# A fused adaLN block on one core: queue orders rearranged within eight slots, three steps of the routing order moved from VectorE to GpSimd

## The chip, the core and the metric

The kernel runs on 1 core of one Trainium2 chip. The metric is the device time of one execution in microseconds (us), the median of several runs. The kernel is written in Bass: each engine (TensorE = PE, VectorE = DVE, ScalarE = ACT, GpSimd = POOL, SyncE = SP) has its own instruction list, written out by hand, and engines wait for each other only by semaphores.

## What is computed

Sixteen sequences of 256 tokens, width 256, pass through one transformer block whose layer norms are modulated by a condition vector. Attention has 16 heads of width 16; the feed-forward part has 8 experts of width 512, mixed with top-p weights (cumulative probability 0.9).

```python
h = _layernorm(x) * (1 + ca) + sa
x = x + ga * attention(h)
h = _layernorm(x) * (1 + cb) + sb
probs = softmax(h @ router_w.T)
w = _top_p_weights(probs, 0.9)     # keep experts in falling order until the sum passes 0.9
out = 0
for e in range(8):
    y = (silu(h @ gate_w[e].T) * (h @ up_w[e].T)) @ down_w[e].T
    out = out + y * w[:, e:e+1]
x = x + gb * out
```

`_top_p_weights` is made without a sort: for each expert the kernel adds the probabilities of all experts that stand before it in falling order (ties by index) and keeps the expert where that sum is at most 0.9.

## The kernel before

**Stage one** takes one batch (a sequence of 256 tokens) into flight per iteration; 21 iterations, n = -1 to 19, run as a software pipeline. Iterations -1 to 5 and 14 to 19 are written out, 6 to 13 are a hardware loop of four passes with two iterations each (`run_stage_one`, L266). Iteration q works on several batches at once: it projects q, k and v of batch q, takes the score maxima and the exponentials of batches q-1 and q-2, the output projection and the second layer norm of b2 = q-2, the router and the first two ("early") experts of b3 = q-3, and the rest of these experts of b4 = q-4. All matmuls are split into two float16 parts, so a product is three matmuls (`product`, L1184).

An iteration is divided into **eight slots**. In each slot PE does, for one head pair, transposed scores for the exponentials (`scores_transposed`, L1243) and scores for the maxima (`scores`, L1226), then one piece of the early experts' gate and up product (`gate_up_piece`, L1191, 12 matmuls into bank 5); between these stand the jobs that come once in an iteration: the q product after slot 0's piece, the k product after slot 1's, the router (L1365), the v product and the output projection after slot 5's, the two `early_down` products of each expert. The bodies called `iteration(q)` of the five engines set the order; nothing is scheduled by a program.

Each piece goes through a chain: PE writes bank 5, ACT takes a tanh (`tanh_piece`, L590), DVE two steps (`gated_piece`, L941: L947 makes `th_e`, L952 makes `hf_e`), ACT the float16 high part (`hidden_high`, L598), POOL the low part (`hidden_low`, L476). PE's next piece waits for `hf_e` (semaphore `hfe_ready`), since bank 5 holds one piece.

```python
exponentials(q, 1); ...q32, qh...; tanh_piece(q, 1); hidden_high(q, 1)     # ACT, order of a slot
exponentials(q, 2); ...k32, kh...; tanh_piece(q, 2); hidden_high(q, 2)
```

PSUM banks 6 and 7 are shared in turn. Bank 6 holds the q product, then the second expert's down product of b4 (`second_down`), the v product, the first expert's down product. Bank 7 holds the transposed second norm, the k product, then, in its last 16 columns (`ROUTE`, L58), the router's logits, the transposed maxima, the output projection, the transposed first norm. So the router waits until ACT has taken the k product out of bank 7 (L695, `k32_ready`):

```python
if q.real:
    wait(pe, s["k32_ready"], 2 * (q.n + 1))
```

and the v product waits until DVE has added the second expert's share from bank 6 (`second_share`, L955, `acc_ready`), which stands on DVE behind the maxima of slot 5.

The routing on DVE is cut into steps spread over the slots: `route_logits` (slot 2), `route_sum` (slot 4), `route_probabilities` (slot 5: L911 makes `rp`), `route_order` (slot 6: L917 and L918 compare, L920 masks the ties), `route_join` (slot 7, L926), then `route_weigh` (L930), `route_cumulate` (L934) and `route_weights` (L938).

**Stage two** (`run_stage_two`, L276) does the six other experts over all tokens, and the last product with the gate and the residual.

Of the kernel before, what the change touches and what calls it, by code (L numbers as in the profile page):

```python
# [25 lines left out]
P = 128  # L26
# [31 lines left out]
ROUTE = 512 - TT * E  # L58
# [25 lines left out]
def adaln_block(nc, x, wqkv_t, bqkv_p, wo_t, b_o, router_t, gate_t, up_t, down_t, c_t, wmod, out):  # L84
    with ExitStack() as ctx:
# [349 lines left out]
        def _(pool):  # L435
# [40 lines left out]
            def hidden_low(c, slot):  # L476

                a, i = piece_of(c, slot)
                if a.real:
                    wait(pool, s["hideh_ready"], CHUNKS * a.n + i + 1)  # L480
                    pool.tensor_tensor(hid_el[:, i // IJ, i % IJ, :], hf_e[:, i % 2, :], hid_eh[:, i // IJ, i % IJ, :],  # L481
                                       ALU.subtract).then_inc(s["hidel_ready"], 1)

            def iteration(q):
                ahead, b2, b3 = q.at(1), q.at(-2), q.at(-3)

                hidden_low(q, 0)
                divided(b2, 0)
# [9 lines left out]
                hidden_low(q, 1)  # L498

                if ahead.real:  # L500
                    inverse_deviation(mv1, ve1, rs1, nb1, 1, ahead.n)
                if q.real:
# [12 lines left out]
                hidden_low(q, 5)  # L515

                if b2.real:
                    wait(pool, s["proj_ready"], b2.n + 1)
                    wait(pool, s["ga_in"], 16 * (b2.n + 1))
                    pool.tensor_tensor(proj[:, :, :], proj[:, :, :], ga_bc[:, :].unsqueeze(1).to_broadcast([P, TT, D]),  # L520
                                       ALU.mult).then_inc(s["gated_ready"], 1)
                    wait(pool, s["gated_ready"], b2.n + 1)
                    wait(pool, xr_in[b2.par], 16 * (b2.half + 1))
                    tile = xr[:, b2.par, :, :]
                    pool.tensor_tensor(tile, tile, proj[:, :, :], ALU.add).then_inc(s["x1_ready"], 1)
                hidden_low(q, 6)
# [6 lines left out]
                hidden_low(q, 7)  # L533
# [23 lines left out]
        def _(act):  # L557
# [40 lines left out]
            def hidden_high(c, slot):  # L598

                a, i = piece_of(c, slot)  # L600
# [36 lines left out]
            def iteration(q):  # L637
# [3 lines left out]
                exponentials(q, 0)  # L641
                tanh_piece(q, 0)
# [11 lines left out]
                hidden_high(q, 0)  # L654
# [34 lines left out]
                exponentials(q, 2)  # L689
                if q.real:  # L690
# [11 lines left out]
                hidden_high(q, 2)  # L702

                exponentials(q, 3)
                attention_high(b2, 0)
                tanh_piece(q, 3)
# [4 lines left out]
                hidden_high(q, 3)  # L711
# [7 lines left out]
                exponentials(q, 4)  # L719
                if ahead.real:  # L720
                    normalise(xn1, rs1, nb1, 1, xa[:, ahead.par, :, :], ahead.n)
                tanh_piece(q, 4)
                hidden_high(q, 4)
# [3 lines left out]
                exponentials(q, 5)  # L727
                tanh_piece(q, 5)
                attention_high(b2, 1)
                hidden_high(q, 5)  # L730
# [3 lines left out]
                exponentials(q, 6)  # L734
                if q.real:
# [9 lines left out]
                hidden_high(q, 6)  # L745
# [16 lines left out]
                exponentials(q, 7)  # L762
                tanh_piece(q, 7)
# [4 lines left out]
                hidden_high(q, 7)  # L768
# [30 lines left out]
        def _(dve):  # L799
# [114 lines left out]
            def route_order(a):  # L914

                wait(dve, s["rp_ready"], a.n + 1)
                dve.tensor_tensor(ties[:, :, :, :], other, mine, ALU.is_equal).then_inc(s["ties_ready"], 1)  # L917
                dve.tensor_tensor(before[:, :, :, :], other, mine, ALU.is_gt).then_inc(s["before_ready"], 1)  # L918
                wait(dve, s["ties_ready"], a.n + 1)
                dve.tensor_tensor(ties[:, :, :, :], ties[:, :, :, :], earlier[:, :, :].unsqueeze(1).to_broadcast([P, TT, E, E]),  # L920
                                  ALU.mult).then_inc(s["tied_ready"], 1)

            def route_join(a):
                wait(dve, s["before_ready"], a.n + 1)
                wait(dve, s["tied_ready"], a.n + 1)
                dve.tensor_tensor(before[:, :, :, :], before[:, :, :, :], ties[:, :, :, :], ALU.add).then_inc(s["joined_ready"], 1)  # L926

            def route_weigh(a):
                wait(dve, s["joined_ready"], a.n + 1)
                dve.tensor_tensor(ties[:, :, :, :], before[:, :, :, :], other, ALU.mult).then_inc(s["weighed_ready"], 1)  # L930
# [67 lines left out]
            def iteration(q):  # L998
# [18 lines left out]
                gated_piece(q, 1)  # L1017
                if ahead.real:
                    wait(dve, x_in[ahead.par], 16 * (ahead.half + 1))
                    statistics(bn1, parts1, mv1, 1, xa[:, ahead.par, :, :], ahead.n)  # L1020
                if first_time(q, -1):
# [32 lines left out]
                maxima(q, 4)  # L1054
                turned(b2, 1)
                route(route_sum)
# [9 lines left out]
                route(route_probabilities)  # L1066
# [25 lines left out]
                route(route_join)  # L1092
                gated_piece(q, 7)
                route(route_weigh, route_cumulate, route_weights)
# [55 lines left out]
        def _(pe):  # L1150
# [133 lines left out]
            def iteration(q):  # L1284
# [34 lines left out]
                def maxima_transposed():  # L1319
                    if b1.real:  # L1320
# [3 lines left out]
                        if b3.real:  # L1324
                            wait(pe, s["lsh_ready"], b3.n + 1)
# [5 lines left out]
                def output_projection():  # L1331
                    if b2.real:
# [4 lines left out]
                        if b3.real and not b1.real:  # L1337
                            wait(pe, s["lsh_ready"], b3.n + 1)
# [26 lines left out]
                def router():  # L1365
                    if b3.real:
                        wait(pe, s["h2h_ready"], b3.n + 1)
                        wait(pe, s["h2l_ready"], b3.n + 1)
                        if q.real:
                            wait(pe, s["k32_ready"], 2 * (q.n + 1))  # L1370
                        for t in range(TT):
                            tokens = bass.ds(S * b3.n + t * P, P)
                            mm = product(bank[:, 7, ROUTE + t * E:ROUTE + (t + 1) * E],
# [12 lines left out]
                def second_down(t):  # L1386
                    if t == 0 and b4.real:
                        if q.real:
                            wait(pe, s["q32_ready"], 2 * (q.n + 1))
                        wait(pe, s["first_ready"], TT * (b4.n + 1))  # L1390
# [13 lines left out]
                if first_time(q, 0):  # L1404
# [3 lines left out]
                    gates()  # L1408

# [3 lines left out]
                router()  # L1413
# [111 lines left out]
```

## Time and profile before

| what | value |
|---|---|
| runs | 1423.6, 1424.7, 1426.43 us; median 1424.7 |
| the profiled execution | 1419.09 us, its span 1417.4 us |
| busy: PE, DVE, ACT, POOL | 1320.1, 963.6, 632.9, 322.4 us |
| granted TensorE clock, mean | 0.975 |
| stage one | to about 655 us of the span |

A line of the profile groups the instructions of one source line: how many, the busy time of all, the mean of one, and the time that the engine sat idle just before them with what released it. PE's idle time is what the end of the program can gain; another engine's idle time is only worth something where PE waits for that engine.

### The profile page before, as it was taken

How to read it: one execution, taken by the hardware profiler on the slowest of the kernel's cores; microseconds unless marked ns; L12 is line 12 of the kernel's file. 1: busy time of each engine (PE TensorE's matmuls, PEld its weight loads, DVE VectorE, ACT ScalarE, POOL GpSimd, SP SyncE). 2: the span in 40 equal slices, each digit the busy share in tenths (PEclk: the TensorE clock that was granted, in tenths of full speed). 3: DMA queues.
4: the chain of work that ended last, by engine and by line, in shares of the span. 5: the costliest groups of instructions: out<-in, count | busy, mean ns of one | idle time of the engine just before them, and what ended most of it. 6: DMA issues, size and time to landing. Idle time of an engine off the chain costs nothing.

```text
span 1417.4 us, 28431 instructions
## 1 busy us (share of the span) xinstructions
PE 1320.1 (93%) x10124; PEld 836.9 (59%) x10124; DVE 963.6 (68%) x1829; ACT 632.9 (45%) x1180; POOL 322.4 (23%) x417
## 2 busy tenths in 40 slices
PE   5779989899999899989999999999999999999997
PEld 3336666666666666666556565656665665656565
DVE  4768777777777777646666666666676666666677
ACT  3566666666555666643333333333333333333222
POOL 3235444444444444441000000000000000000332
PEclk8779999999999999999999999999999999999999
DMA  6422222222222232101000100010010002000223
GB/s 187 127 70 67 61 61 65 64 59 60 63 61 57 54 100 53 30 9 46 1 0 0 45 0 0 0 44 0 0 44 0 0 0 89 0 0 0 74 83 95
DMA packets 81529, 62.70 MB, mean 44 GB/s; under 512 B 7072, under 2 KB 75584, under 8 KB 81472
## 3 DMA queue, kind: packets, MB, share of 16 engines
q1 hardware_dynamic: 81472, 61.95, 15.6%
q8 instruction: 34, 0.56, 0.2%
q14 instruction: 23, 0.19, 0.0%
HBM read 44.99 MB, written 16.81 MB: 44 GB/s over the span
## 4 chain that ended last, share of the span: by engine, by line
PE 77%; DVE 9%; ACT 6%; issue 6%; POOL 1%; DMA 1%; ACTq 0%; DVEq 0%; SPq 0%; POOLq 0%
PE bank L1188 71%; DVE mx L973 2%; PE bank L1271 2%; PE bank L1238 2%; DVE hf_e L952 2%; DVE th_e L947 2%; ACT prob L614 2%; PE bank L1254 1%; ACT th_e L596 1%; ACT h2T L564 1%; DVE acc L962 1%; ACT q L673 1%; ACT q L695 1%; DMA qst<-nm 1%; DVE ties L917 0%
## 5 line engine op out<-in xcount | busy, mean ns | idle before, releaser
L1188 PE MATMUL bank<-h2h,gu_h 128*128 (+2 forms) x1280 | 434.4, 339 | 15.3 <-DVE hf_e L952 14.0
L1188 PE MATMUL bank<-h2l,gu_h 128*128 (+2 forms) x1280 | 433.8, 339 | 0.0
L1188 PE MATMUL bank<-h2h,gu_l 128*128 (+2 forms) x1280 | 433.6, 339 | 0.0
L1188 PE MATMUL bank<-dn_h,qst 128*128 128x256 f16 x768 | 209.3, 273 | 0.9 <-issue 0.9
L1188 PE MATMUL bank<-dn_h,kst 128*128 128x256 f16 x768 | 209.3, 273 | 0.0
L1188 PE MATMUL bank<-dn_l,qst 128*128 128x256 f16 x768 | 209.3, 273 | 0.0
L1120 DVE SCALAR_TENSOR_TENSOR prob<-prob,bank 128x512 f32<-128x512 f32 x192 | 131.6, 686 | 111.7 <-ACT prob L782 111.7
L782 ACT ACTIVATE prob<-bank 128x512 f32<-128x512 f32 x192 | 113.5, 591 | 198.5 <-PE bank L1188 198.1
L1188 PEld LDWEIGHTS bank<-h2h,gu_h 128*128 128x128 f16 x1280 | 125.9, 98 | 123.8 <-issue 34.4
L1188 PEld LDWEIGHTS bank<-h2h,gu_l 128*128 128x128 f16 x1280 | 126.3, 99 | 97.4 <-issue 0.3
L973 DVE TENSOR_REDUCE mx<-bank 128x4 f32<-128x1024 f32 x128 | 156.3, 1221 | 39.8 <-PE bank L1238 39.2
L545 POOL TENSOR_TENSOR vx<-acc,at 128x512 f32<-128x512 f32 x14 | 17.7, 1289 | 721.7 <-DVE acc L1111 721.7
L1188 PEld LDWEIGHTS bank<-h2l,gu_h 128*128 128x128 f16 x1280 | 126.1, 99 | 80.8
L614 ACT ACTIVATE prob<-bank 128x1024 f32<-128x1024 f32 x128 | 129.7, 1013 | 39.7 <-PE bank L1254 39.1
L784 ACT ACTIVATE qst<-q 128x512 f16<-128x512 f32 x96 | 60.5, 630 | 157.6 <-DVE q L1123 157.6
L481 POOL TENSOR_TENSOR hid_el<-hf_e,hid_eh 128x256 f16<-128x256 f32 x128 | 86.5, 676 | 177.3 <-ACT hid_eh L604 177.3
L784 ACT ACTIVATE qst<-hT 128x512 f16<-128x512 f32 x96 | 60.5, 630 | 148.0 <-DVE hT L1123 148.0
L1126 DVE TENSOR_TENSOR kst<-hT,qst 128x512 f16<-128x512 f32 x96 | 74.3, 774 | 66.8 <-ACT qst L784 66.8
L1126 DVE TENSOR_TENSOR kst<-q,qst 128x512 f16<-128x512 f32 x96 | 66.4, 692 | 66.8 <-ACT qst L784 66.8
L947 DVE SCALAR_TENSOR_TENSOR th_e<-th_e,bank 128x256 f32<-128x256 f32 x128 | 53.6, 419 | 84.1 <-ACT th_e L596 83.1
L604 ACT ACTIVATE hid_eh<-hf_e 128x256 f16<-128x256 f32 x128 | 53.3, 417 | 110.8 <-DVE hf_e L952 110.8
L1188 PEld LDWEIGHTS bank<-dn_h,qst 128*128 128x128 f16 x768 | 75.2, 98 | 24.9 <-issue 1.2
(143 smaller groups left out, 2090.1 us busy)
## 6 DMA issues: line engine op xcount, KB each, us to landing
qst<-q_scratch SPq DMA_DIRECT2D x96, 64.0 KB, 2.9
kst<-k_scratch SPq DMA_DIRECT2D x96, 64.0 KB, 3.1
xa<-in_x SPq DMA_DIRECT2D x16, 256.0 KB, 3.0
staged<-in_gate_t SPq DMA_DIRECT2D x8, 512.0 KB, 3.9
staged<-in_up_t SPq DMA_DIRECT2D x8, 512.0 KB, 4.8
staged<-in_down_t SPq DMA_DIRECT2D x8, 512.0 KB, 5.7
xr<-in_x SPq DMA_DIRECT2D x16, 256.0 KB, 2.8
residual<-xr SPq DMA_DIRECT2D x16, 256.0 KB, 2.2
```

The source lines that it names most:

```text
L481: pool.tensor_tensor(hid_el[:, i // IJ, i % IJ, :], hf_e[:, i % 2, :], hid_eh[:, i // IJ, i % IJ, :], ALU.subtract).then_inc(s["hidel_read ...
L604: act.activation(hid_eh[:, i // IJ, i % IJ, :], hf_e[:, i % 2, :], ACT.Copy).then_inc(s["hideh_ready"], 1)
L614: act.activation(prob[:, pair // 2 % 2, r:r + 2, :, :].rearrange("p a b c -> p (a b c)"), bank[:, 2:4, :].rearrange("p a b -> p (a b)"), A ...
L782: act.activation(th[j % 2], bank[:, 2 * (j % 2), :], ACT.Tanh, scale=0.5 / GU_SCALE).then_inc(s["th_ready"], 1)
L784: act.activation(hid_h[:, par, j, :], hf[j % 2], ACT.Copy).then_inc(s["hidh_ready"], 1)
L947: dve.scalar_tensor_tensor(out=th_e[:, :], in0=th_e[:, :], scalar=1.0, in1=bank[:, which, 0:S], op0=ALU.add, op1=ALU.mult).then_inc(s["sge ...
L952: dve.scalar_tensor_tensor(out=hf_e[:, i % 2, :], in0=th_e[:, :], scalar=0.5 / GU_SCALE ** 2, in1=bank[:, which, S:2 * S], op0=ALU.mult, o ...
L973: dve.tensor_reduce(mx[:, :, odd, col:col + 2].rearrange("p t i -> p i t"), bank[:, 0:2, :].rearrange("p i (t s) -> p i t s", t=TT), AX.X, ...
L1120: dve.scalar_tensor_tensor(out=sg[j % 2], in0=th[j % 2], scalar=1.0, in1=bank[:, 2 * (j % 2), :], op0=ALU.add, op1=ALU.mult).then_inc(s["s ...
L1126: dve.tensor_tensor(hid_l[:, par, j, :], hf[j % 2], hid_h[:, par, j, :], ALU.subtract).then_inc(s["hidl_ready"], 1)
L1188: mm = pe.matmul(dst, w, a, start=(i == 0), stop=(i == len(terms) - 1))
L1238: mm = pe.matmul(bank[:, i, t * S:(t + 1) * S], qe[rows, b.par, odd, k, t * P:(t + 1) * P], kh[rows, b.par, k, :], start=True, stop=True, ...
```

## The change

1. PE: the router moves from slot 2 (behind the third head group's weighted values) to the end of slot 1, behind the k product. Its logits go to bank 6 instead of bank 7, so it waits for `q32_ready` (and, for b4, `first_ready`) and no longer for `k32_ready`; `second_down` now waits for `lsh_ready`, and the transposed maxima and the output projection no longer do.
2. ACT: `hidden_high` of a slot's piece moves behind the exponentials of the next slot (slot 7's into the next iteration, `hidden_high(q, -1)`); the first expert's share of b4 goes to the head of the iteration; q's eviction goes ahead of `exponentials(q, 1)`, `pexp` and `attention_high` change places. POOL's `hidden_low(q, 7)` moves likewise, and `hidden_low(q, 5)` goes behind the residual.
3. DVE: `route_probabilities` and the two comparisons move from slots 5 and 6 to slot 4, ahead of its `gated_piece`; the first norm's statistics go ahead of slot 1's `gated_piece`; `route_cumulate` and `route_weights` go to slot 6.
4. The mask, the join and the weighing (before L920, L926, L930) are made by POOL in a new `route_order`, behind `attention_low(b2, 1)` and ahead of the residual.

```diff
@@ POOL
+            def route_order(b):
+
+                if b.real:
+                    wait(pool, s["ties_ready"], b.n + 1)
+                    pool.tensor_tensor(ties[:, :, :, :], ties[:, :, :, :], earlier[:, :, :].unsqueeze(1).to_broadcast([P, TT, E, E]),
+                                       ALU.mult).then_inc(s["tied_ready"], 1)
+                    wait(pool, s["before_ready"], b.n + 1)
+                    wait(pool, s["tied_ready"], b.n + 1)
+                    pool.tensor_tensor(before[:, :, :, :], before[:, :, :, :], ties[:, :, :, :], ALU.add).then_inc(s["joined_ready"], 1)
+                    wait(pool, s["joined_ready"], b.n + 1)
+                    pool.tensor_tensor(ties[:, :, :, :], before[:, :, :, :], rp[:, :, :].unsqueeze(2).to_broadcast([P, TT, E, E]),
+                                       ALU.mult).then_inc(s["weighed_ready"], 1)
...
                 attention_low(b2, 1)
-                hidden_low(q, 5)
+                route_order(b3)
@@ ACT
-                exponentials(q, 0)
-                tanh_piece(q, 0)
                 if b4.real:
...
-                hidden_high(q, 0)
+                exponentials(q, 0)
+                hidden_high(q, -1)
+                tanh_piece(q, 0)
...
-                exponentials(q, 1)
                 if q.real:
...
+                exponentials(q, 1)
+                hidden_high(q, 0)
                 tanh_piece(q, 1)
-                hidden_high(q, 1)
...
                 exponentials(q, 2)
+                hidden_high(q, 1)
                 if q.real:
@@ DVE
-                logits = bank[:, 7, ROUTE:ROUTE + TT * E].rearrange("p (t e) -> p t e", t=TT)
+                logits = bank[:, 6, 0:TT * E].rearrange("p (t e) -> p t e", t=TT)
...
                 maxima(q, 4)
+                route(route_sum)
                 turned(b2, 1)
-                route(route_sum)
+                route(route_probabilities, route_order)
                 gated_piece(q, 4)
...
                 maxima(q, 6)
-                route(route_order)
+                route(route_cumulate)
                 gated_piece(q, 6)
+                route(route_weights)
@@ PE
                         if q.real:
-                            wait(pe, s["k32_ready"], 2 * (q.n + 1))
+                            wait(pe, s["q32_ready"], 2 * (q.n + 1))
+                        if b4.real:
+                            wait(pe, s["first_ready"], TT * (b4.n + 1))
...
+                router()
 
                 scores_transposed(q, 2)
                 scores(q, 2)
                 weighted_values(b2, 2)
-                router()
                 gate_up_piece(q, 2)
```

On PE, in iteration 14 from the last k matmul to the piece of slot 2, before (`wr` are the router's weights, `qst`/`kst` the stacked q and k, `vx` the values, `gu` the experts' gate and up weights):

```order
L1188 MATMUL bank<-hh,wq_l 128x256
L1254 MATMUL bank<-qst,kst 128x256 x4
L1238 MATMUL bank<-kh,qe 128x256 x4
L1271 MATMUL bank<-prob,vx 32x256 x8
L1188 MATMUL bank<-wr_h,h2h 128x8
...
L1188 MATMUL bank<-wr_h,h2l 128x8
L1188 MATMUL bank<-h2h,gu_h 128x256
```

and now:

```order
L1188 MATMUL bank<-hh,wq_l 128x256
L1188 MATMUL bank<-wr_h,h2h 128x8
...
L1188 MATMUL bank<-wr_h,h2l 128x8
L1254 MATMUL bank<-qst,kst 128x256 x4
L1238 MATMUL bank<-kh,qe 128x256 x4
L1271 MATMUL bank<-prob,vx 32x256 x8
L1188 MATMUL bank<-h2h,gu_h 128x256
```

The router's twelve small matmuls now stand ahead of slot 2's scores; the weighted values stand directly ahead of the piece.

On DVE, in iteration 14 from the maxima of slot 4 to the share that the v product waits for, before:

```order
L973 TENSOR_REDUCE mx<-bank 128x2x2
L983 STREAM_TRANSPOSE tq<-bank 128x512
L985 RECIPROCAL rec<-tq 128x16
L905 TENSOR_REDUCE psum_r<-pexp 128x2
L907 RECIPROCAL prec<-psum_r 128x2
L947 SCALAR_TENSOR_TENSOR th_e<-th_e,bank 128x256
L952 SCALAR_TENSOR_TENSOR hf_e<-th_e,bank 128x256
L993 STREAM_TRANSPOSE hT<-at 128x256
L973 TENSOR_REDUCE mx<-bank 128x2x2
L962 SCALAR_TENSOR_TENSOR acc<-bank,wts,acc 128x256 x2
```

and now:

```order
L974 TENSOR_REDUCE mx<-bank 128x2x2
L918 TENSOR_REDUCE psum_r<-pexp 128x2
L920 RECIPROCAL prec<-psum_r 128x2
L984 STREAM_TRANSPOSE tq<-bank 128x512
L986 RECIPROCAL rec<-tq 128x16
L924 TENSOR_TENSOR rp<-pexp,prec 128x16
L930 TENSOR_TENSOR ties<-rp 128x128
L931 TENSOR_TENSOR before<-rp 128x128
L948 SCALAR_TENSOR_TENSOR th_e<-th_e,bank 128x256
L953 SCALAR_TENSOR_TENSOR hf_e<-th_e,bank 128x256
L994 STREAM_TRANSPOSE hT<-at 128x256
L974 TENSOR_REDUCE mx<-bank 128x2x2
```

Three routing instructions (`rp` and the two comparisons) stand now ahead of slot 4's piece, and with it ahead of the maxima and the share behind them.

## Rows read from the trace of the kernel before

**Rows 1.** Windows: us, busy PE, PEld, DVE, ACT, POOL, granted clock, DMA.

```profile
346.23:385.49 39.26, 36.12 (x343) 24.23 (x344) 27.91 (x62) 23.55 (x48) 17.45 (x25) 0.91 0.23 57
...
462.46:499.81 37.35, 33.80 (x344) 23.28 (x344) 27.85 (x62) 23.57 (x48) 17.67 (x25) 1.00 0.23 53
499.81:535.73 35.92, 33.09 (x343) 22.84 (x344) 27.80 (x63) 23.46 (x48) 17.71 (x25) 1.00 0.35 100
...
655.00:1417.40 762.40, 754.69 (x4632) 454.35 (x4632) 501.36 (x806) 245.39 (x411) 34.26 (x21) 0.99 0.08 24
```

**Rows 2.** Waits of PE over the whole span: us in total, times, longest.

```profile
PE bank L1188 <- ACT q L695: 20.6, 13, 1.9
PE bank L1188 <- DVE hf_e L952: 14.0, 28, 0.9
PE bank L1188 <- DVE acc L962: 8.3, 12, 0.7
```

**Rows 3.** Timeline of PE, one loop iteration: start, us, then [idle before <-releaser].

```profile
473.40 0.18 PE L1188 MATMUL bank<-wr_h,h2h 128*128 128x8 f16 x1 [1.61 <-ACT q L695]
...
474.56 0.27 PE L1188 MATMUL bank<-h2h,gu_h 128*128 x1 [0.17 <-issue]
...
477.52 0.28 PE L1188 MATMUL bank<-h2h,gu_h 128*128 x1 [0.61 <-DVE hf_e L952]
...
487.55 0.28 PE L1188 MATMUL bank<-wq_h,hh 128*128 128x256 f16 x1 [0.69 <-DVE acc L962]
495.07 0.27 PE L1188 MATMUL bank<-h2h,gu_h 128*128 x1 [0.43 <-DVE hf_e L952]
```

**Rows 4.** Timeline of PE, the router of the written-out iteration 14.

```profile
510.32 0.17 PE L1188 MATMUL bank<-wr_h,h2h 128*128 128x8 f16 x1 [1.18 <-ACT q L695]
...
510.62 0.27 PE L1188 MATMUL bank<-h2h,gu_h 128*128 128x256 f16 x1
```

**Rows 5.** Timeline of ACT, slots 1 and 2 of the loop iteration.

```profile
471.41 1.00 ACT L614 ACTIVATE prob<-bank 128x1024 f32<-128x1024 f32 x1
472.32 0.83 ACT L695 ACTIVATE q<-bank,bias_s 128x256 f32<-128x256 f32 x2
473.34 0.63 ACT L700 ACTIVATE kh<-q 128x512 f16<-128x512 f32 x1 [0.19 <-DMA q_scratch<-ql]
```

**Rows 6.** Timeline of DVE, slots 4 and 5 of the loop iteration.

```profile
483.93 0.42 DVE L947 SCALAR_TENSOR_TENSOR th_e<-th_e,bank 128x256 f32<-128x256 f32 x1 [0.47 <-ACT th_e L596]
...
485.48 1.23 DVE L973 TENSOR_REDUCE mx<-bank 128x4 f32<-128x1024 f32 x1 [0.32 <-PE bank L1238]
486.62 0.87 DVE L962 SCALAR_TENSOR_TENSOR acc<-bank,wts,acc 128x256 f32 x2
487.40 0.17 DVE L911 TENSOR_TENSOR rp<-pexp,prec 128x16 f32<-128x16 f32 x1
```

**Rows 7.** Timeline of DVE, the routing steps of slot 6 in the loop iteration.

```profile
492.17 0.48 DVE L917 TENSOR_TENSOR ties<-rp 128x128 f32<-128x128 f32 x1
492.57 0.28 DVE L918 TENSOR_TENSOR before<-rp 128x128 f32<-128x128 f32 x1
492.78 1.36 DVE L920 TENSOR_TENSOR ties<-ties,earlier 128x128 f32<-128x128 f32 x1
```

**Rows 8.** Timeline of POOL in the loop iteration.

```profile
467.62 1.16 POOL L492 TENSOR_TENSOR h2l<-h2T,h2h 128x512 f32 x1 [0.64 <-ACT h2h L663]
...
483.32 0.62 POOL L467 TENSOR_TENSOR at<-tq,rec 128x256 f32<-128x256 f32 x1 [1.22 <-DVE rec L985]
...
491.23 1.27 POOL L520 TENSOR_TENSOR proj<-proj,ga_bc 128x512 f32<-128x512 f32 x1 [1.68 <-DVE proj L1077]
492.58 1.41 POOL L525 TENSOR_TENSOR xr<-xr,proj 128x512 f32<-128x512 f32 x1
```

**Rows 9.** Timeline of ACT at the end of stage one, iteration 19.

```profile
654.02 1.13 ACT L576 ACTIVATE gu_h<-staged 128x512 f16<-128x512 f32 x2
655.06 1.04 ACT L581 ACTIVATE dn_h<-staged 128x1024 f16<-128x1024 f32 x1
```

More of the change, by code:

```diff
@@ L57 @@
 STAGED = 2 * KD * I + IJ * D
-ROUTE = 512 - TT * E
 class Batch:
@@ L476, in hidden_low @@
             def hidden_low(c, slot):
-                a, i = piece_of(c, slot)
+                a, i = piece_of(c, slot) if slot >= 0 else piece_of(c.at(-1), 7)
                 if a.real:
@@ L482, in hidden_low @@
                                        ALU.subtract).then_inc(s["hidel_ready"], 1)
+            def route_order(b):
[9 more added lines that the diff above has]
+                                       ALU.mult).then_inc(s["weighed_ready"], 1)
             def iteration(q):
                 ahead, b2, b3 = q.at(1), q.at(-2), q.at(-3)
-                hidden_low(q, 0)
-                divided(b2, 0)
+                hidden_low(q, -1)
                 if b3.real:
@@ L497, in iteration @@
                     pool.tensor_tensor(ql[:, :, :], q32[:, :, :], qh[:, :, :], ALU.subtract).then_inc(s["ql_ready"], 1)
-                hidden_low(q, 1)
+                hidden_low(q, 0)
+                divided(b2, 0)
                 if ahead.real:
                     inverse_deviation(mv1, ve1, rs1, nb1, 1, ahead.n)
+                hidden_low(q, 1)
                 if q.real:
@@ L525, in iteration @@
                     pool.tensor_tensor(tile, tile, proj[:, :, :], ALU.add).then_inc(s["x1_ready"], 1)
+                hidden_low(q, 5)
                 hidden_low(q, 6)
@@ L598, in hidden_high @@
             def hidden_high(c, slot):
-                a, i = piece_of(c, slot)
+                a, i = piece_of(c, slot) if slot >= 0 else piece_of(c.at(-1), 7)
                 if a.real:
@@ L701, in iteration @@
                 tanh_piece(q, 2)
[L702 to L706, printed above, removed]
                 if b3.real:
@@ L710, in iteration @@
                     act.activation(pexp[:, :, :], lsh[:, :, :], ACT.Exp, scale=1.0 / GU_SCALE).then_inc(s["pexp_ready"], 1)
-                hidden_high(q, 3)
+                exponentials(q, 3)
+                hidden_high(q, 2)
+                tanh_piece(q, 3)
+                attention_high(b2, 0)
                 if first_time(q, 0):
@@ L719, in iteration @@
                 exponentials(q, 4)
+                hidden_high(q, 3)
                 if ahead.real:
@@ L722, in iteration @@
                 tanh_piece(q, 4)
-                hidden_high(q, 4)
                 if first_time(q, 2):
@@ L727, in iteration @@
                 exponentials(q, 5)
+                hidden_high(q, 4)
+                attention_high(b2, 1)
                 tanh_piece(q, 5)
-                attention_high(b2, 1)
-                hidden_high(q, 5)
                 if first_time(q, 2):
@@ L734, in iteration @@
                 exponentials(q, 6)
+                hidden_high(q, 5)
                 if q.real:
@@ L744, in iteration @@
                 tanh_piece(q, 6)
-                hidden_high(q, 6)
                 if first_time(q, 2):
@@ L762, in iteration @@
                 exponentials(q, 7)
+                hidden_high(q, 6)
                 tanh_piece(q, 7)
@@ L918, in route_order @@
                 dve.tensor_tensor(before[:, :, :, :], other, mine, ALU.is_gt).then_inc(s["before_ready"], 1)
[L919 to L930, printed above, removed]
             def route_cumulate(a):
@@ L1016, in iteration @@
                 maxima(q, 1)
-                gated_piece(q, 1)
                 if ahead.real:
@@ L1020, in iteration @@
                     statistics(bn1, parts1, mv1, 1, xa[:, ahead.par, :, :], ahead.n)
+                gated_piece(q, 1)
                 if first_time(q, -1):
@@ L1323, in maxima_transposed @@
                             wait(pe, s["k32_ready"], 2 * (q.n + 1))
-                        if b3.real:
-                            wait(pe, s["lsh_ready"], b3.n + 1)
+                        elif b3.real:
+                            wait(pe, s["h2T_ready"], 2 * (b3.n + 1))
                         for t in range(TT):
@@ L1336, in output_projection @@
                             wait(pe, s["nm_ready"], b1.n + 1)
-                        if b3.real and not b1.real:
-                            wait(pe, s["lsh_ready"], b3.n + 1)
+                        elif b3.real:
+                            wait(pe, s["h2T_ready"], 2 * (b3.n + 1))
                         wait(pe, s["ah_ready"], KD * (b2.n + 1))
@@ L1369, in router @@
                         if q.real:
-                            wait(pe, s["k32_ready"], 2 * (q.n + 1))
+                            wait(pe, s["q32_ready"], 2 * (q.n + 1))
+                        if b4.real:
+                            wait(pe, s["first_ready"], TT * (b4.n + 1))
                         for t in range(TT):
                             tokens = bass.ds(S * b3.n + t * P, P)
-                            mm = product(bank[:, 7, ROUTE + t * E:ROUTE + (t + 1) * E],
+                            mm = product(bank[:, 6, t * E:(t + 1) * E],
                                          lambda k: (h2h[:, k, tokens], h2l[:, k, tokens]),
@@ L1389, in second_down @@
                             wait(pe, s["q32_ready"], 2 * (q.n + 1))
+                        if b3.real:
+                            wait(pe, s["lsh_ready"], b3.n + 1)
                         wait(pe, s["first_ready"], TT * (b4.n + 1))
```

5 lines of the change are left out of this document (removed).

## The prediction, made before the changed kernel ran

> **What bounds the kernel now.** I read the windows first [rows 1]. From 655 us on PE is busy 754.69 of 762.40 us, and the change touches nothing there: stage two is a constant. In stage one a written-out iteration takes 35.92 us with PE busy 33.09, a loop iteration 37.35 with 33.80; DVE (27.9), ACT (23.6) and POOL (17.7) are well below. So PE bounds each iteration, and what can be won is its idle time, 2.8 to 3.6 us in each, and a little of its slow work. The waits of PE [rows 2] say which: 20.6 us in 13 waits for L695, the k product leaving bank 7; 14.0 in 28 for `hf_e`; 8.3 in 12 for `acc`. Thirteen is the number of iterations in which both batch q and the router's batch are real (n = 3 to 15), 8 of them in the loop, so these are one or two waits in every full iteration. PE's timeline [rows 3] gives the places: the router 1.61 us for L695, the piece of slot 3 0.61 for `hf_e`, the v product 0.69 for `acc`, the piece of slot 7 0.43 for `hf_e`. The 13 and 12 differ because in some iterations a recorded wait is too short to be named.
>
> **The change, part by part.**
>
> *The router (a).* It no longer waits for k in bank 7 but for q32 and h2l. In the loop iteration h2l is there at 467.62 + 1.16 = 468.78 [rows 8], and k is only taken from bank 7 from 472.32 on [rows 5]; the router started at 473.40. At its new place, behind the k product, h2l is ready, so the wait goes: **-20.6 us**. What is late next is the piece of slot 2, which then waits for slot 1's `hf_e`; PE still has the scores and the weighted values to do before it, so I take nothing for that (rival 1 prices it).
>
> *The router's own time (b).* In the loop it takes 474.56 - 473.40 = 1.16 us [rows 3], in a written-out iteration 510.62 - 510.32 = 0.30 [rows 4], with the same matmuls. The 0.86 is instruction handling that follows directly on a wait. Without the wait the handling can run while k's matmuls are worked off. Bounds: 0 and 8 x 0.86 = 6.9 us won; no row shows how far PE's instructions run ahead, so I take half: **-3.4**.
>
> *Slot 7's piece (c).* In slot 6 DVE now has L917, L918 and L920 between the maxima and `th_e`, from 492.17 to 494.14 [rows 7], and PE waits 0.43 for the result [rows 3]. They leave that place; only the short sum of `route_cumulate` takes it. Of the 14.0 us for `hf_e`, 13 x 0.61 = 7.9 belong to slot 3; the rest is about 0.4 an iteration: 13 x 0.4 = **-5.2**. Slot 3's 0.61 stays: the same chain tanh, `th_e`, `hf_e` stands behind a piece that is followed by little PE work.
>
> *DVE in slot 4 (d).* `rp` (0.17, [rows 6]) and two comparisons (0.28 each where nothing disturbs them, as L918 [rows 7]) come ahead of slot 4's piece, and with it of the maxima and of the `acc` that the v product already waits for. DVE has 0.47 + 0.32 = 0.79 us idle there [rows 6], and 0.17 + 0.56 = 0.73 would just fit. But POOL's `at` is released by DVE's reciprocal and runs 0.62 us in the same moment [rows 8]. A DVE instruction of this kind meets such a POOL one in slot 6: L920 starts at 492.78, POOL's L525 runs to 492.58 + 1.41 = 493.99, and L920 takes 1.36 and ends 0.15 behind it [rows 7, 8]. L917 likewise takes 0.48 and ends 0.15 behind L520. So I let the first comparison stand until `at` is done, some 0.45 longer: 0.73 + 0.45 - 0.79 = 0.4 an iteration, 13 x 0.4 = **+5.2**, a longer wait for `acc`. Bounds: 0, and 0.17 + 0.28 + 0.62 + 0.28 - 0.79 = 0.56, or 7.3 us in all. The Trainium skill (GPSIMD Engine Reference, Key points) speaks against the change here: GpSimd shares its SBUF interfaces with VectorE and contends with DVE instructions that have two SBUF inputs. By that rule the sum is 1401.7 us; if the long L920 is something else and no comparison stalls, it is 1396.5. The trace agrees with the rule so far (1.36 against 0.28).
>
> *The three steps on POOL (e).* L926 and L930 leave DVE's slot 7, L920 its slot 6, places where DVE then has time to spare; that is in (c). POOL's price for 128 elements isn't in the trace; the nearest rows are 256 elements in 0.62 and 512 in 1.16 to 1.41 [rows 8]. From these I estimate 0.43 each, 1.3 for three in a chain, bounds 0.9 (half of 0.62 each) and 3.5 (three at 1.16, as if length didn't matter). POOL sits idle 1.68 us before L520 [rows 8], and `hidden_low(5)` leaves that stretch too. Cost: nothing. If that cover is gone, the residual is late, behind it `hidden_low(5)`, and behind that the first expert's down product (rival 3).
>
> *ACT's order (f).* The exponentials of a slot no longer stand behind a `hidden_high` that waits for DVE. That brings k32 forward, for which PE no longer waits. Against it, slot 2's tanh stands behind the exponentials and behind k32 and kh, 471.41 to 473.97 in a row [rows 5]. PE's own work of the slot takes about as long. I take nothing; if the tanh had to wait out half of kh's 0.63, it would be 13 x 0.3 = 3.9.
>
> *The end of stage one (g).* In iteration 19 `hidden_high(q, 1)` falls behind two late weight splits and the down split, which ran behind it from 654.02 to 656.10, 2.1 us [rows 9]. They can start while DVE still makes `hf_e`, for which ACT only waited before, so I let half of them delay the high part, and with it the low part and the last down product: **+1.0**, between 0 and 2.1.
>
> *Clock.* One loop iteration took 39.26 us at a granted clock of 0.91, so partly at 1.2 instead of 2.4 GHz, 1.9 more than the one at 1.00 [rows 1]. Whether a denser PE loses that isn't to be seen: 0, with 1.9 either way.
>
> Sum: -20.6 - 3.4 - 5.2 + 5.2 + 0 + 0 + 1.0 = **-23.0 us**. The profiled execution took 1419.09 us (span 1417.4), so it would take 1396.1; the median of the runs shown is 1424.7, 5.6 higher, and against it the forecast is **1401.7 us**. Best ends: -20.6 - 6.9 - 5.2 + 1.0 - 1.9 = -33.6, or 1391. Worst ends: -20.6 - 5.2 + 7.3 + 3.9 + 1.0 + 1.9 = -11.7, or 1413.
>
> **The rivals.**
>
> 1. *Half of the router's wait comes back at the next piece.* Slot 1's tanh now stands on ACT behind q32, qh, the exponentials and `hidden_high(0)`, and DVE does the first norm's statistics ahead of slot 1's `gated_piece`; if `hf_e` is late by 0.8 us, slot 2's piece waits for it. For it: the chain is long on two engines. Against: the weighted values and scores stand before the piece. 10.3 of the 20.6 back: 1412.
>
> 2. *The wait only changes its name.* PE loses the same 1.6 us, at slot 2's or slot 3's piece or through slot 5's `acc`; a step off the critical chain was taken. Against it: PE's work without waits is 33.1 us, and no other engine needs more than 28 us. 1424, within the 0.2% (2.8 us) that a measurement of this kernel can tell.
>
> 3. *POOL becomes the bound; slower.* Place: the three steps stand ahead of the residual, and `hidden_low(5)` now stands behind it. `proj` is released at 491.23; PE's first down product starts about a piece's length behind 495.07, at 496.4, while the low part would be ready at 493.99 + 0.67 = 494.7, less the 0.4 won in (c): 1.3 us of slack. So POOL may take 1.68 + 1.3 = 3.0 us for three steps unpunished; to eat the 23 us (1.77 an iteration) as well, it needs over 4.75, 1.6 each, four times my estimate. At 2.0 each the loss is 13 x 3.0 = 39, against 23 won: 1441. For it: broadcast operands in all but one, and the steps wait on each other. Against: L520 has a broadcast operand too and takes 1.27 for four times the elements. The Trainium skill (GPSIMD Engine Reference, Engine selection) sends elementwise work to VectorE, as about twice as fast with two inputs; by that the steps take an estimated 0.56 each, far from 1.6, and rival 3 keeps a small chance.
>
> **How the numbers follow.** Forecast 0.68, rival 1 0.17, rival 2 0.07, rival 3 0.08. The first two are faster by over 0.2%: 0.85. Rival 2 is the same: 0.07. Rival 3 is slower: 0.08. The forecast's own ends are 1391 and 1413; the range of 8 in 10 holds most of them and rival 1's middle: 1390 to 1414.
>
> **What would show it.** Right: in the waits of PE the 13 for L695 are gone; the router directly follows k in the loop; slot 7's wait for `hf_e` is gone and slot 3's 0.6 still there; the wait for `acc` has grown to about 1.1; iterations of about 35.4 us in the loop and 34.8 written out. The router's length in the loop decides (b), the length of the first comparison in slot 4 decides (d), POOL's three steps decide (e). Wrong: a wait of over half a us before slot 2's piece (rival 1), or PE waiting for `hid_el` in slot 7 of each iteration (rival 3).

## The result, and the profile after

| | before | after |
|---|---|---|
| median of the runs, us | 1425.53 | 1383.12 (1382.24 to 1384.24) |
| ratio, 95% interval | | 0.9705 (0.9688 to 0.9721) |
| the profiled execution, us | 1419.09 | 1383.68 |
| its mean granted clock | 0.975 | 0.984 |
| busy PE, DVE, ACT, POOL, us | 1320.1, 963.6, 632.9, 322.4 | 1304.9, 940.6, 626.0, 338.3 |

The change is 42.4 us faster, where 23.0 were forecast; the time lies 7 us below the range. Between the two profiled executions the difference is 35.4 us. By the starts of the iterations on PE it lies so: the start of the span -3.9, n = 4 and 5 -2.9, the eight loop iterations -22.2, n = 14 and 15 -3.7, n = 16 to 19 -1.4, stage two -1.4.

PE's waits after the change, over the whole span (us in total, times, longest), to be read against [rows 2]:

```profile
PE bank L1188 <- DVE hf_e L953: 15.2, 24, 1.3
PE bank L1188 <- DVE acc L963: 8.8, 12, 0.8
...
PE bank L1188 <- POOL hid_el L480: 5.5, 2, 3.9
...
PE bank L1327 <- DVE mx L974: 2.2, 2, 1.4
```

The wait for the k product's eviction, 20.6 us before, has no line any more. The one for `hf_e` has hardly changed in sum (14.0 before), and the one for `acc` is 0.5 longer. The line for `hid_el` is of two waits in the whole span.

Windows after (us, busy PE, PEld, DVE, ACT, POOL, granted clock, DMA share, GB/s). The first three are one iteration long, and each begins some 8 us ahead of an iteration's start: among the written-out ones, in the loop, and from the end of the loop into iteration 14. Then the whole loop, and stage two:

```profile
112.20:146.69 34.49, 33.05 (x343) 22.99 (x344) 26.03 (x60) 22.96 (x48) 18.52 (x27) 1.00 0.28 67
392.13:427.36 35.23, 33.17 (x345) 22.98 (x344) 26.53 (x60) 22.99 (x48) 18.54 (x27) 1.00 0.26 64
462.50:496.91 34.41, 33.02 (x343) 22.99 (x343) 26.12 (x60) 22.86 (x48) 18.53 (x27) 1.00 0.29 67
...
189.42:470.85 281.43, 265.13 (x2738) 183.74 (x2738) 212.87 (x472) 183.78 (x377) 147.80 (x217) 1.00 0.25 63
...
620.98:1382.00 761.02, 753.29 (x4632) 453.67 (x4632) 500.99 (x806) 244.33 (x409) 34.46 (x21) 1.00 0.08 24
```

The same window of before, its eight loop iterations:

```profile
196.16:499.81 303.65, 275.89 (x2737) 188.31 (x2738) 222.91 (x496) 187.95 (x377) 140.31 (x193) 0.98 0.23 59
```

Eight iterations went from 303.65 to 281.43 us, so from 37.96 to 35.18 each (forecast 35.4; written out 34.4, forecast 34.8). The second number to read is the granted clock: 1.00 throughout the loop after, 0.98 before, where one iteration stood at 0.91 [rows 1]. That is, TensorE was partly at 1.2 instead of 2.4 GHz before, and never in the loop after. Three of the eight iterations of before were so, the one of [rows 1] and these two:

```profile
385.49:423.66 38.17, 35.29 (x344) 23.76 (x344) 27.86 (x62) 23.46 (x48) 17.64 (x25) 0.96 0.23 59
423.66:462.46 38.80, 35.27 (x345) 23.97 (x344) 27.87 (x62) 23.50 (x48) 17.44 (x25) 0.96 0.21 58
```

The five others took 37.35 to 37.69 us at a clock of 1.00, so the falls cost 3.8 us in this one execution. They lie at the end of the router's wait for k, from 0.3 us ahead of the router's start to 1.7 behind it. For the first of them, a stretch ahead of the router and one behind its start, and the router on PE's timeline:

```profile
353.00:357.00 4.00, 2.56 (x33) 1.22 (x30) 2.58 (x10) 2.78 (x7) 1.87 (x3) 1.00 0.21 64
357.50:361.50 4.00, 3.82 (x26) 2.68 (x26) 1.37 (x5) 0.60 (x2) 2.00 (x3) 0.50 0.00 0
```

```profile
357.49 0.19 PE L1188 MATMUL bank<-wr_h,h2h 128*128 128x8 f16 x1 [1.93 <-ACT q L695]
```

PE's timeline of one loop iteration after: the router, the scores behind it, the pieces of slots 2 and 3, the v product:

```profile
407.99 0.17 PE L1188 MATMUL bank<-wr_h,h2h 128*128 128x8 f16 x1
...
408.37 0.39 PE L1254 MATMUL bank<-qst,kst 49*128 49x256 f16 x4
...
410.56 0.27 PE L1188 MATMUL bank<-h2h,gu_h 128*128 x1 [0.47 <-DVE hf_e L953]
...
413.75 0.28 PE L1188 MATMUL bank<-h2h,gu_h 128*128 x1 [0.69 <-DVE hf_e L953]
...
423.92 0.28 PE L1188 MATMUL bank<-wq_h,hh 128*128 128x256 f16 x1 [0.76 <-DVE acc L963]
```

Against [rows 3]: the router starts without a wait and takes 408.37 - 407.99 = 0.38 us instead of 1.16. Slot 2's piece has a new wait of 0.47, slot 3's has 0.69 (0.61 before), the v product 0.76 (0.69), and slot 7's piece has none (0.43).

### The profile page after: what moved, and what is told of

Read it like the earlier page. It is cut to its first block, busy times and chain, and to the rows that moved or that the text cites. A ratio compares the mean times of both kernels' runs of the same rounds, so it can differ in the third digit from the quotient of the medians.

```text
span 1382.0 us, 28458 instructions
## 1 busy us (share of the span) xinstructions
PE 1304.9 (94%) x10124; PEld 831.7 (60%) x10124; DVE 940.6 (68%) x1781; ACT 626.0 (45%) x1180; POOL 338.3 (24%) x465
## 4 chain that ended last, share of the span: by engine, by line
PE 78%; DVE 11%; issue 5%; ACT 2%; POOL 1%; DMA 1%; SPq 0%; DVEq 0%; ACTq 0%; POOLq 0%
PE bank L1188 70%; DVE mx L974 3%; PE bank L1271 2%; PE bank L1238 2%; PE bank L1254 2%; DVE th_e L948 1%; PE bank L1281 1%; DVE hf_e L953 1%; DVE tq L984 1%; DVE acc L963 1%; DVE bn L891 1%; DMA qst<-nm 1%; ACT q L709 1%; ACT th_e L609 1%; DVE parts L899 0%
## 5 line engine op out<-in xcount | busy, mean ns | idle before, releaser
L558 POOL TENSOR_TENSOR vx<-acc,at 128x512 f32<-128x512 f32 x14 | 17.9, 1312 | 720.1 <-DVE acc L1111 720.1
L1188 PEld LDWEIGHTS bank<-dn_l,qst 128*128 128x128 f16 x768 | 75.2, 98 | 23.7
```

The lines of the kernel that those rows point to most:

```text
L1188: mm = pe.matmul(dst, w, a, start=(i == 0), stop=(i == len(terms) - 1))
```

## The experiments

The theory at this point: PE's idle time is dear twice, once by its length, once because TensorE's clock falls in some of these iterations and the median of before carries that. The rival: the other 19 us come out of the many reordered steps on ACT, DVE and POOL. Eleven kernels tell these apart. "Before" beside each is the kernel before on the same chip in the same session; its medians were 1423.62 to 1425.67.

**The router's move alone.** The kernel before, with the router behind the k product, in bank 6, and with its changed waits; nothing else.

```diff
-                logits = bank[:, 7, ROUTE:ROUTE + TT * E].rearrange("p (t e) -> p t e", t=TT)
+                logits = bank[:, 6, 0:TT * E].rearrange("p (t e) -> p t e", t=TT)
...
-                            wait(pe, s["k32_ready"], 2 * (q.n + 1))
+                            wait(pe, s["q32_ready"], 2 * (q.n + 1))
...
+                router()
...
-                router()
```

> The kernel before with the router's move alone (bank 6, behind the k product, its waits). Theory 1 (the router's wait of 20.6 us and its 0.86 us of handling in each loop iteration carry most of the gain, and a PE that idles less spends less time at the low clock): 1396 to 1404 us against 1425.5, with a somewhat longer wait of slot 3's piece, since slot 2's tanh then stands behind k32 and kh. Theory 2 (the order on ACT carries it): 1415 or more.

Measured: 1397.29 us (1396.15 to 1397.69), before 1423.62; ratio 0.982 (0.9786 to 0.9854), mean granted clock 0.980. Its waits of PE, and a window of its loop:

```profile
PE bank L1188 <- DVE hf_e L952: 16.5, 30, 0.9
PE bank L1188 <- DVE acc L962: 8.3, 12, 0.7
PE bank L1327 <- DVE mx L973: 7.6, 11, 1.8
```

```profile
196.00:490.00 294.00, 275.46 (x2842) 189.74 (x2843) 227.80 (x512) 194.23 (x392) 144.51 (x198) 1.00 0.24 61
```

The time is in the range of theory 1. 26.3 us come from this part, more than (a) and (b) together were given (24.0), although some of the wait came back: the transposed maxima wait for DVE's `mx` 7.6 us in 11 places, before only 3.3 in 2, and the pieces for `hf_e` 2.5 longer. The window, which lies in its loop, has a granted clock of 1.00.

**Everything but the router.** The changed kernel with the router back in bank 7 behind the weighted values: the reverse of the diff above.

> The changed kernel with the router undone (bank 7, old place, old waits), all else as changed. Theory 1: the wait for k32 and the slow handling in the loop come back, 1405 to 1412 us. Theory 2: within 8 us of 1383.

Measured: 1419.37 us (1415.94 to 1421.75, ten runs); ratio 0.9972 (0.9956 to 0.9987), clock 0.969 to 0.972. Its waits of PE, and the window of its loop:

```profile
PE bank L1189 <- ACT q L710: 22.4, 13, 2.1
PE bank L1189 <- DVE acc L964: 8.8, 12, 0.8
...
PE bank L1189 <- DVE hf_e L954: 5.5, 11, 0.9
```

```profile
188.00:525.00 337.00, 310.54 (x3004) 209.48 (x2997) 233.64 (x520) 203.78 (x414) 162.14 (x237) 0.94 0.22 58
```

Neither range held this. All the other edits are worth 4.3 us alone, so they don't carry the 19 us by themselves: 8.5 us less waiting for `hf_e`, and yet little won. The clock in the loop is 0.94; each of its eight iterations is partly at 1.2 GHz, by windows of 0.91 or 0.96, and each fall lies at the router, from 0.2 us ahead of its start to 1.8 behind it. The two parts alone give 26.3 + 4.3 = 30.6 of 42.4; 11.8 us belong to neither.

**Nothing but a busy PE.** The kernel before; ahead of its wait for k, PE makes twelve matmuls into bank 6, which nobody reads. No wait is removed from the program.

```diff
                         if q.real:
+                            wait(pe, s["q32_ready"], 2 * (q.n + 1))
+                            if b4.real:
+                                wait(pe, s["first_ready"], TT * (b4.n + 1))
+                            for r in range(12):
+                                pe.matmul(bank[:, 6, 0:S], wq_h[:, 0, 0:P], hh[:, 0, :], start=True, stop=True)
                             wait(pe, s["k32_ready"], 2 * (q.n + 1))
```

> The kernel before with 12 matmuls of 256 columns, whose result nobody reads, in front of the router's wait for k32 (1.3 us of PE work in a wait of 1.2 to 1.6 us), so that PE is busy there and nothing else moves. If idle time of PE is what lets its clock fall in stage one, the stretches at 1.2 GHz in the loop go and the time is 1412 to 1421 us against 1425.5. If the falls have nothing to do with it: within 3 us of 1425.5 or above.

Measured: 1415.23 us (1411.51 to 1417.95, six runs), before 1423.62; ratio 0.9936 (0.9911 to 0.9962), clock 0.980 to 0.983. The window of its loop, and PE's timeline in one of its iterations, the unread matmuls (x12), the router, the piece of slot 2:

```profile
196.00:499.00 303.00, 285.99 (x2873) 197.98 (x2872) 226.15 (x507) 191.90 (x383) 143.26 (x197) 1.00 0.24 60
```

```profile
320.93 1.48 PE L1374 MATMUL bank<-hh,wq_h 128*128 128x256 f16 x12
322.50 0.18 PE L1188 MATMUL bank<-wr_h,h2h 128*128 128x8 f16 x1
...
323.68 0.27 PE L1188 MATMUL bank<-h2h,gu_h 128*128 x1 [0.16 <-issue]
```

8.4 us faster with work added and no order changed. The matmuls fill 1.48 us of what was idle; the granted clock of the loop is 1.00. The router still takes 323.68 - 322.50 = 1.18 us: the wait for k stands directly ahead of it, even where PE has hardly idled.

**The same in the kernel with the router back.** The twelve unread matmuls added to "everything but the router".

> The changed kernel with the router undone, as in e2_router_back (1419.4 us, granted clock 0.969), and 12 unread matmuls of 256 columns in front of its wait for k32. The orders and waits are those of e2. If e2 loses the gain of the other parts to stretches of 1.2 GHz that PE's idle time brings, the clock rises to 0.98 or more and the time falls to 1404 to 1410 us. If it loses it in waits alone: 1417 to 1422.

Measured: 1408.30 us (1406.88 to 1409.76), before 1424.55; ratio 0.9901 (0.9863 to 0.9939), clock 0.982 to 0.983. Its loop's window, to be read against the one of 0.94 above:

```profile
188.00:525.00 337.00, 319.25 (x3217) 220.75 (x3214) 242.44 (x542) 210.08 (x427) 167.53 (x245) 1.00 0.25 65
```

1419.37 - 1408.30 = 11.1 us, with the router where it was. So the idle time at the router costs, by the clock, 8.4 us in the order of before and 11.1 in the changed one, and of the 11.8 us that belong to neither part the clock accounts for the difference, 2.7. The rest is no matter of the clock. With the loop at 1.00 on both sides, the router's move is worth 1415.23 - 1397.29 = 17.9 us in the order of before, and 1408.30 - 1383.12 = 25.2 in the changed one: the router alone runs into the late `mx` (7.6 us), which in the changed kernel is 2.2. On top of the router's move the other edits are worth 1397.29 - 1383.12 = 14.2 us, so the rival was wrong only for these edits by themselves. These differences are between sessions in part, whose medians of the kernel before lie up to 2 us apart.

**The bank or the place.** The changed kernel, with the router in bank 6 but at its old place, behind slot 2's weighted values.

```diff
-                router()
...
                 weighted_values(b2, 2)
+                router()
                 gate_up_piece(q, 2)
```

> The changed kernel with the router in bank 6 but at its old place, behind slot 2's weighted values. If the bank (and with it the wait for k32) is what matters and PE handles the router's instructions ahead whenever no wait stops it, the time is 1381 to 1386 us and the router takes 0.3 us in the loop. If the place matters (handling comes back at 0.86 us in each of 8 loop iterations): about 1390.

Measured: 1383.21 us (1382.44 to 1383.59); ratio 0.9709 (0.9674 to 0.9745): as the changed kernel. The first and the last of the router's matmuls, in a loop iteration:

```profile
409.21 0.18 PE L1188 MATMUL bank<-wr_h,h2h 128*128 128x8 f16 x1
...
409.50 0.17 PE L1188 MATMUL bank<-wr_h,h2l 128*128 128x8 f16 x1
```

The twelve start within 0.3 us there too. So it is the bank, and with it the absent wait for k, that counts, not the place.

**The three steps back on DVE**, behind slot 5's piece, the rest of the change kept.

```diff
-                route_order(b3)
...
                 gated_piece(q, 5)
+                route(route_mask, route_join, route_weigh)
```

> The changed kernel with the three arithmetic steps back on DVE, all three behind slot 5's gated_piece, where DVE sits idle for 2.1 us. Theory: the move to GpSimd as such is worth nothing, 1382 to 1385 us; what helped was that the steps left slot 6. Rival: DVE needs the relief, 1387 or more.

Measured: 1383.24 us (1382.74 to 1384.19); ratio 0.9709 (0.9674 to 0.9745). Once the steps stand away from the pieces, it makes no difference which engine does them; GpSimd as such is worth nothing here.

**The statistics back behind slot 1's piece** on DVE, to take slot 2's new wait away.

```diff
                 maxima(q, 1)
+                gated_piece(q, 1)
                 if ahead.real:
...
-                gated_piece(q, 1)
```

> The changed kernel with the first norm's statistics behind slot 1's gated_piece again. The new wait of 0.47 us for hf_e at slot 2's piece in the loop comes from the statistics, three of which stand still behind GpSimd: without it 8 x 0.47 = 3.8 us less, 1379. Rival: the wait stays (the tanh is late on ACT) and the norm comes later: 1383 or more.

Measured: 1384.05 us (1383.76 to 1384.91); ratio 0.9716 (0.9681 to 0.9752). A miss. PE's timeline in a loop iteration:

```profile
410.64 0.39 PE L1327 MATMUL bank<-ident,mx 128*16 128x128 f32 x2 [0.61 <-DVE mx L974]
...
412.38 0.28 PE L1188 MATMUL bank<-h2h,gu_h 128*128 x1 [0.70 <-DVE hf_e L953]
```

Slot 2's wait is gone, but the transposed maxima now wait for `mx` (6.5 us in 10 places, 2.2 in 2 in the changed kernel): the statistics only stand in front of other work. The wait passed on.

**The share ahead of slot 5's maxima** on DVE, in the changed kernel.

```diff
-                maxima(q, 5)
                 second_share(b4)
+                maxima(q, 5)
```

> The changed kernel with second_share ahead of slot 5's maxima on DVE. If the v product waits for acc only because of that order, the 0.7 us in each of 13 iterations goes: 1374 us, and the wait for acc is gone from PE's list. If the delayed maxima hold up slot 6's scores or the residual instead: 1383 or more.

Measured: 1372.30 us (1371.34 to 1373.16); ratio 0.9647 (0.9613 to 0.968). The 8.8 us for `acc` are gone, and nothing took their place: 10.8 us better than the changed kernel.

**Both of these.** The last two edits together.

> The changed kernel with second_share ahead of slot 5's maxima (1372.3 alone) and the statistics behind slot 1's gated_piece. If the two waits are independent, 1372.3 - 3.8 = 1368.5. If one takes the other's place: 1372 or more.

Measured: 1372.20 us (1370.63 to 1376.48); ratio 0.9637 (0.9597 to 0.9677). No more than the share's move alone.

**The router as a filler.** The kernel with the share's move; the router goes behind slot 2's piece, where slot 3's piece waits, and ACT's `pexp` and DVE's `route_logits` later with it.

```diff
-                router()
...
                 gate_up_piece(q, 2)
+                router()
```

> e5_share_first (1372.3 us) with the router behind slot 2's piece, where PE waits 0.7 us for hf_e; route_logits behind the negated maxima, pexp behind attention_high(0). If the router's 0.3 us fill that wait, 13 x 0.3 = 4 us less: 1368. If slot 2's piece waits 0.3 us longer for slot 1's hf_e instead: 1371 to 1374.

Measured: 1371.20 us (1370.32 to 1372.31); ratio 0.9636 (0.96 to 0.9673). PE's timeline, slots 2 and 3:

```profile
403.01 0.28 PE L1188 MATMUL bank<-h2h,gu_h 128*128 x1 [0.78 <-DVE hf_e L953]
...
406.19 0.28 PE L1188 MATMUL bank<-h2h,gu_h 128*128 x1 [0.40 <-DVE hf_e L953]
```

Slot 3 waits 0.40 instead of 0.69, slot 2 waits 0.78 instead of 0.48: again passed on. 1.1 us below the share's move alone, with overlapping runs. The kernels with the share's move are the best of the study, 11 to 12 us ahead of the changed one.

**The share's move in the kernel before.** The same edit as above, alone.

> The kernel before with second_share ahead of slot 5's maxima and nothing else. Its wait for acc is 8.3 us in all. If a wait is worth its length: 1417 us. If PE's idle time also costs clock: 1408 to 1415, at a granted clock above 0.975.

Measured: 1419.87 us (1414.96 to 1422.27, ten runs), before 1424.55; ratio 0.9965 (0.9946 to 0.9984), clock 0.966 to 0.972. Its waits of PE, and the window of its loop:

```profile
PE bank L1188 <- ACT q L695: 20.5, 13, 1.9
PE bank L1188 <- DVE hf_e L952: 10.8, 23, 0.9
PE bank L1188 <- POOL al L474: 7.2, 15, 1.6
```

```profile
196.00:499.00 303.00, 281.36 (x2709) 188.99 (x2707) 219.77 (x488) 185.06 (x370) 138.15 (x188) 0.94 0.22 57
```

Both expectations missed. The wait for `acc` is gone here too (8.3 before), and `hf_e` is 3.2 less, but `al` has 3.7 us more and the clock is no better: with the router's wait still there, each of the eight loop iterations has a fall, 0.1 to 2.3 us behind the router's start. 4.7 us, where the same edit brings 10.8 with the router's wait gone. So it isn't any idle time that counts: taking away 0.7 us in front of the v product saved no clock, filling the router's wait did.

## Why the prediction was wrong, point by point

The direction, the places and the first term were right; the size was not. The step that failed is **"Clock. ... 0, with 1.9 either way"**, and with it the sentence that carried the profiled execution's 5.6 us over to the median unchanged.

*Clock.* The 35 runs of the kernel before beside the experiments go from 1416.85 us, at a mean granted clock of 0.977, to 1427.54, at 0.967; 24 of them lie between 0.967 and 0.969. A line through them falls by 8.9 us per 0.01 (correlation -0.93). The four runs of the changed kernel are at 0.984 to 0.985. From 0.969, the upper end of that cluster, to 0.984 this line gives 1.5 x 8.9 = 13.4 us. Of these, 5.6 are the gap between the profiled execution (0.975) and the median shown: I took it for an offset that stays, and it was lost clock that the change gets back. The other 7.8 were, by the line, in the profiled execution too; 3.8 of them can be seen, the three falls in its loop. The iteration at 0.91 [rows 1] stood in front of me; I priced it as one iteration's accident. That PE's idle time at the router was the cause is shown by the two kernels with unread matmuls: 8.4 and 11.1 us with nothing but a busy PE where it used to wait. These two are what was measured of the clock; 13.4 is the line's. The line can be tried at 0.981, where it gives 1413.6 us: the kernel of before with unread matmuls, at 0.980 to 0.983, took 1415.2, with the work of these matmuls in it.

*The router's wait (a):* right for the whole change: the line of 20.6 us is gone. By itself the router's move gave some of it back to `mx` and `hf_e`, by 4.3 and 2.5 us; so much of *rival 2* is true.

*The router's own time (b):* mis-sized. I took half of 0.86; the router takes 0.38 us, so 8 x 0.78 = 6.2 was won, near the upper bound of 6.9 and 2.8 more than 3.4. With a wait for k directly ahead it stays at 1.18 in the loop (unread matmuls), at the old place without that wait it is about 0.3. The wait ahead of it goes with the slow handling, not the place.

*Slot 7's piece (c):* right; its wait of 0.43 is gone. Added up by slots from PE's timeline it was 5.6 us in all, 5.2 forecast.

*DVE in slot 4 (d):* the stall is there, but not where I put it, and the sum was wrong. DVE and POOL in the changed kernel (start, us):

```profile
419.77 0.11 DVE L924 TENSOR_TENSOR rp<-pexp,prec 128x16 f32<-128x16 f32 x1
419.91 0.29 DVE L930 TENSOR_TENSOR ties<-rp 128x128 f32<-128x128 f32 x1
420.12 0.71 DVE L931 TENSOR_TENSOR before<-rp 128x128 f32<-128x128 f32 x1
420.75 0.41 DVE L948 SCALAR_TENSOR_TENSOR th_e<-th_e,bank 128x256 f32<-128x256 f32 x1
...
421.90 1.19 DVE L974 TENSOR_REDUCE mx<-bank 128x4 f32<-128x1024 f32 x1
```

```profile
419.93 0.75 POOL L466 TENSOR_TENSOR at<-tq,rec 128x256 f32<-128x256 f32 x1 [0.75 <-DVE rec L986]
...
424.05 0.45 POOL L487 TENSOR_TENSOR ties<-ties,earlier 128x128 f32<-128x128 f32 x1
424.65 0.45 POOL L491 TENSOR_TENSOR before<-before,ties 128x128 f32<-128x128 f32 x1
425.18 0.45 POOL L493 TENSOR_TENSOR ties<-before,rp 128x128 f32<-128x128 f32 x1
427.61 1.28 POOL L533 TENSOR_TENSOR proj<-proj,ga_bc 128x512 f32<-128x512 f32 x1 [1.97 <-DVE proj L1078]
```

The first comparison ran in 0.29; the second took 0.71 and ended 0.15 behind `at` (420.83 and 420.68), 0.43 longer than without: I had estimated 0.45, for the first. The second agrees with the Trainium skill (GPSIMD Engine Reference, Key points), that GpSimd contends with DVE instructions of two SBUF inputs. The first has two such inputs as well and ran beside `at`; why it was spared no run here shows. And the wait for `acc` grew by 0.07 in a loop iteration, not 0.4: 0.5 us in all (8.3 to 8.8) instead of 5.2. I had added up whole lengths, 0.73 + 0.45 = 1.18; on DVE each of these instructions starts before the one ahead of it has ended, and the three put the piece off by 420.75 - 419.77 = 0.98. The idle time of 0.79 took most of that: slot 5's maxima start 4.56 us behind slot 4's instead of 4.38.

*POOL's steps (e):* right. 0.45 us each (estimate 0.43), and POOL is idle for 1.97 us behind them; rival 3 had no ground.

*ACT's order (f):* the term put at nothing, with up to 3.9, came in part. Slot 2's tanh now starts right behind `kh`, 0.3 us behind the end of its piece on PE (412.03); before it started with that end. ACT in the changed kernel:

```profile
411.80 0.63 ACT L714 ACTIVATE kh<-q 128x512 f16<-128x512 f32 x1 [0.19 <-ACT q L709]
412.33 0.36 ACT L609 ACTIVATE th_e<-bank 128x256 f32<-128x256 f32 x1
```

Slot 3's piece, which waits for that `hf_e`, waits 10.2 us in all, 7.5 before: 2.7 lost.

*The end of stage one (g):* right. The last down product waits 3.9 us for `hid_el`, 3.1 before: 0.8 lost, 1.0 forecast. That n = 16 to 19 took 1.4 us less all the same comes from other waits and from the clock there, 0.97 before and 1.00 after.

*Rival 1* came true on a small scale: slot 2's piece waits 0.47 for `hf_e` in the loop, 8 x 0.47 = 3.8 us, by the mechanism it named: the statistics stand on DVE ahead of that piece (with them behind it the wait was gone), and beside POOL's work two of their smallest instructions take 0.53 and 0.54 us, 0.16 where POOL is idle:

```profile
408.45 0.53 DVE L899 SCALAR_TENSOR_TENSOR parts<-parts 128x2 f32<-128x2 f32 x1
...
409.01 0.54 DVE L902 SCALAR_TENSOR_TENSOR mv<-parts 128x2 f32<-128x2 f32 x1
```

The account: 23.0 forecast + 13.4 clock + 2.8 (b) + 0.4 (c) + 4.7 (d) - 2.7 (f) + 0.2 (g) - 3.8 (slot 2) = 38.0, for 42.4 measured. The clock term comes from a line through runs of another kernel, and the start of the span (-3.9) is partly in it; what makes up the other 4 us stays open. That a loop iteration came out at 35.2 with 35.4 forecast is partly luck: (b) and (d) each brought some 0.3 us more in it, slots 2 and 3 took 0.55 back. Two slips in the working carry no weight: the ends of the range left (g) at 1.0, where its own bounds 0 and 2.1 give 1390 and 1414; and `acc` has 12 waits, not 13, because only n = 4 to 15 have a b4 whose share the v product waits for.

## What to carry to other kernels

Ask of every wait for a shared PSUM bank whether another bank is free at that time: the router's wait was for k's eviction and not for anything it reads. A regular idle time on TensorE can cost more than its length, since the clock may fall with it, as it did here at the router's wait; so put the granted clock of all runs beside their times before taking one profiled execution for the kernel, and don't expect the gains of parts to add up while one such wait is left. After taking a wait away, look where it went: two of three further edits here only passed it on, while the one that put DVE's step ahead of work that PE didn't need yet kept its gain.

## What was not expected of the hardware

- One wait of PE of 1.6 to 2.1 us in each loop iteration goes with falls to 1.2 GHz at its end, in some iterations and not in others (three of eight in the profiled loop of before, all eight in that of "everything but the router"). The changed kernel has waits of 0.5 to 0.8 us in its loop and a clock of 1.00 there. Matmuls that nobody reads took 8.4 to 11.1 us off the whole.
- The same twelve small matmuls of the router take 0.3 to 0.4 us with no wait ahead of them that holds PE up, and 1.16 to 1.18 in the loop where one does, even with PE idle for only some 0.1 us. In a written-out iteration they take 0.30 behind a wait of 1.18 [rows 4].
- Two DVE instructions of two elements per partition (L899, L902) take 0.53 instead of 0.16 us while POOL is at work; two others of that size in the same stretch (L896, L900) stay at 0.15 and 0.16. That POOL is the cause was not tried by itself.
